# First logits of a two-layer graph network: turned one-hots built from lines of node numbers, eight row buffers, key copies on GpSimd

## What was changed

TensorE now makes, for each tile, a product of the low parts spread over 128 columns with the identity, which leaves in each partition the line of the tile's 128 low parts. ScalarE takes the absolute difference to the partition's own number (`E.lane`), and then relu(1 - difference), which is the turned one-hot. VectorE's comparison is gone. The low parts are cast to bfloat16 on ScalarE two steps ahead. GpSimd copies the node numbers and low parts to `keyS` and `loS`. There are 8 row buffers instead of 4, the loop's body has 8 steps instead of 4, and the lines have two PSUM buffers where the turned one-hots had one. The look-up products and VectorE's three passes stay as they are.

```diff
+        UR = 8
+        rows = tmp("l0_rows", [P, UR, GS, RS], F32)
+        lob = tmp("l0_lob", [P, UR, GS], BF16)
+        dist = tmp("l0_dist", [P, 2, GS, P], BF16)
...
-        psT = pst("l0_psT", [P, GS, P])
+        psL = [pst(f"l0_psL{k}", [P, GS, P]) for k in (0, 1)]
...
+            @block.gpsimd
+                def keys(it, u):
+                    pool.wait_ge(s_in[u], 16 * it + 16)
+                    nc.gpsimd.tensor_copy(E.keyS[:, at(it, u)], rows[:, u, :, 2 * B])
+                    nc.gpsimd.tensor_copy(E.loS[:, at(it, u)], rows[:, u, :, 2 * B + 1]).then_inc(s_keys, 1)
...
-                def turned(par):
+                def lines(u):
                     for j in range(GS):
-                        last = twice(nc, psT[:, j], oh[:, par, j], E)
-                    last.then_inc(s_T, 1)
+                        last = nc.tensor.matmul(psL[u % 2][:, j], bc(lob[:, u, j:j + 1], [P, P]), E.identb[:, :],
+                                                start=True, stop=True)
+                    last.then_inc(s_L, 1)
...
                     if not final:
-                        pe.wait_ge(s_oh, g1 + 1)
+                        pe.wait_ge(s_lo, g1 + 1)
                         pe.wait_ge(s_ohT, g1)
-                        turned(1 - par)
-                    pe.wait_ge(s_ohT, g1)
-                    pe.wait_ge(s_used, g1 + U - 2)
+                        lines((u + 1) % UR)
+                    pe.wait_ge(s_ohT, g1 + 1)
+                    pe.wait_ge(s_used, g1 + UR - 2)
...
-                def copies(it, u):
-                    act.wait_ge(s_T, g1)
-                    act.wait_ge(s_q, g1)
-                    nc.scalar.activation(ohT[:, par], psT[:, :, :], ACT.Copy).then_inc(s_ohT, 1)
-                    act.wait_ge(s_in[u], 16 * it + 16)
-                    nc.scalar.activation(E.keyS[:, at(it, u)], rows[:, u, :, 2 * B], ACT.Copy)
-                    nc.scalar.activation(E.loS[:, at(it, u)], rows[:, u, :, 2 * B + 1], ACT.Copy).then_inc(s_keys, 1)
+                def low(it, u):
+                    act.wait_ge(s_in[u], 16 * it + 16)
+                    nc.scalar.activation(lob[:, u], rows[:, u, :, 2 * B + 1], ACT.Copy).then_inc(s_lo, 1)
+
+                def onehots(it, u, ahead):
+                    par, g1 = u % 2, it * UR + u + 1
+                    if ahead:
+                        low(it + (u + 2) // UR, (u + 2) % UR)
+                    act.wait_ge(s_L, g1)
+                    nc.scalar.activation(dist[:, par], psL[par], ACT.Abs, bias=E.lane[:, 0:1], scale=-1.0).then_inc(s_dist, 1)
                     act.wait_ge(s_q, g1)
+                    act.wait_ge(s_dist, g1)
+                    nc.scalar.activation(ohT[:, par], dist[:, par], ACT.Relu, bias=E.ones[:, 0:1], scale=-1.0).then_inc(s_ohT, 1)
...
-                def onehots(it, u):
-                    dve.wait_ge(s_in[u], 16 * it + 16)
-                    nc.vector.tensor_tensor(oh[:, u % 2], bc(E.iotab[:, None, None, :], [P, GS, 2, B]),
-                                            bc(rows[:, u, :, 2 * B + 1][:, :, None, None], [P, GS, 2, B]),
-                                            ALU.is_equal).then_inc(s_oh, 1)
```

More of the change, by code:

```diff
@@ L946, in pst @@
             return banks(nc, st, name, shape)
-        rows = tmp("l0_rows", [P, U, GS, RS], F32)
-        oh = tmp("l0_oh", [P, 2, GS, 2, B], BF16)
+        UR = 8
+        rows = tmp("l0_rows", [P, UR, GS, RS], F32)
+        lob = tmp("l0_lob", [P, UR, GS], BF16)
+        dist = tmp("l0_dist", [P, 2, GS, P], BF16)
         ohT = tmp("l0_ohT", [P, 2, GS, P], BF16)
@@ L952, in phase_logits0 @@
         dot = tmp("l0_dot", [P, 2, GS, H], F32)
-        psT = pst("l0_psT", [P, GS, P])
+        psL = [pst(f"l0_psL{k}", [P, GS, P]) for k in (0, 1)]
         psQ = [pst(f"l0_psQ{k}", [P, GS, P]) for k in (0, 1)]
[L955 to L958, removed]
+        s_in = [sem(f"l0_in{u}") for u in range(UR)]
+        s_used, s_keys, s_lo, s_L, s_ohT, s_q, s_link, s_dist = (
+            sem("l0_" + k) for k in ("used", "keys", "lo", "L", "ohT", "q", "link", "dist"))
+        n, rest = divmod(NT // GS, UR)
+        assert rest >= 2
         ss = E.ss.rearrange("p (t f) -> p t f", f=RS)
         def at(it, u):
-            return bass.ds(it * (U * GS) + u * GS, GS)
+            return bass.ds(it * (UR * GS) + u * GS, GS)
         with nc.Block() as block:
@@ L967, in load @@
                 def load(it, u):
-                    sp.wait_ge(s_used, it * U + u + 1)
-                    sp.wait_ge(s_keys, it * U + u + 1)
+                    sp.wait_ge(s_used, it * UR + u + 1)
+                    sp.wait_ge(s_keys, it * UR + u + 1)
                     sp.dma_start(rows[:, u], ss[:, at(it, u), :]).then_inc(s_in[u], 16)
                 with sp.Fori(0, n) as it:
-                    for u in range(U):
+                    for u in range(UR):
                         load(it, u)
@@ L976, in _ @@
                     load(n, u)
-                for u in range(U):
+                for u in range(UR):
                     sp.wait_ge(s_in[u], 16 * (n + (u < rest)))
+            @block.gpsimd
+            def _(pool):
+                def keys(it, u):
+                    pool.wait_ge(s_in[u], 16 * it + 16)
+                    nc.gpsimd.tensor_copy(E.keyS[:, at(it, u)], rows[:, u, :, 2 * B])
+                    nc.gpsimd.tensor_copy(E.loS[:, at(it, u)], rows[:, u, :, 2 * B + 1]).then_inc(s_keys, 1)
+                pool.sem_inc(s_keys, UR)
+                with pool.Fori(0, n) as it:
+                    for u in range(UR):
+                        keys(it, u)
+                for u in range(rest):
+                    keys(n, u)
             @block.tensor
             def _(pe):
-                def turned(par):
+                def lines(u):
                     for j in range(GS):
-                        last = twice(nc, psT[:, j], oh[:, par, j], E)
-                    last.then_inc(s_T, 1)
+                        last = nc.tensor.matmul(psL[u % 2][:, j], bc(lob[:, u, j:j + 1], [P, P]), E.identb[:, :],
+                                                start=True, stop=True)
+                    last.then_inc(s_L, 1)
                 def queries(it, u, blocks, final):
-                    par, g1 = u % 2, it * U + u + 1
+                    par, g1 = u % 2, it * UR + u + 1
                     if not final:
-                        pe.wait_ge(s_oh, g1 + 1)
+                        pe.wait_ge(s_lo, g1 + 1)
                         pe.wait_ge(s_ohT, g1)
-                        turned(1 - par)
-                    pe.wait_ge(s_ohT, g1)
-                    pe.wait_ge(s_used, g1 + U - 2)
+                        lines((u + 1) % UR)
+                    pe.wait_ge(s_ohT, g1 + 1)
+                    pe.wait_ge(s_used, g1 + UR - 2)
                     for j in range(GS):
@@ L1003, in _ @@
                 pe.sem_inc(s_q, 2)
-                pe.wait_ge(s_oh, 1)
-                turned(0)
+                pe.wait_ge(s_lo, 1)
+                lines(0)
                 with pe.Fori(0, n) as it:
-                    for u in range(U):
-                        queries(it, u, eight_blocks(nc, PE, E.blkS, it * U + u, E.NB), False)
+                    for u in range(UR):
+                        queries(it, u, eight_blocks(nc, PE, E.blkS, it * UR + u, E.NB), False)
                 for u in range(rest):
-                    queries(n, u, eight_blocks(nc, PE, E.blkS, n * U + u, E.NB), u == rest - 1)
+                    queries(n, u, eight_blocks(nc, PE, E.blkS, n * UR + u, E.NB), u == rest - 1)
@@ L1023, in _ @@
-                act.sem_inc(s_keys, U)
+                def low(it, u):
+                    act.wait_ge(s_in[u], 16 * it + 16)
+                    nc.scalar.activation(lob[:, u], rows[:, u, :, 2 * B + 1], ACT.Copy).then_inc(s_lo, 1)
+                def onehots(it, u, ahead):
+                    par, g1 = u % 2, it * UR + u + 1
+                    if ahead:
+                        low(it + (u + 2) // UR, (u + 2) % UR)
+                    act.wait_ge(s_L, g1)
+                    nc.scalar.activation(dist[:, par], psL[par], ACT.Abs, bias=E.lane[:, 0:1], scale=-1.0).then_inc(s_dist, 1)
+                    act.wait_ge(s_q, g1)
+                    act.wait_ge(s_dist, g1)
+                    nc.scalar.activation(ohT[:, par], dist[:, par], ACT.Relu, bias=E.ones[:, 0:1], scale=-1.0).then_inc(s_ohT, 1)
@@ L1024, in _ @@
+                act.sem_inc(s_ohT, 1)
+                for u in (0, 1):
+                    low(0, u)
                 with act.Fori(0, n) as it:
-                    for u in range(U):
-                        copies(it, u)
+                    for u in range(UR):
+                        onehots(it, u, True)
                 for u in range(rest):
-                    copies(n, u)
+                    onehots(n, u, u + 2 < rest)
             @block.vector
@@ L1032, in _, with logits @@
                 link = Link(dve, s_link)
-                def onehots(it, u):
```

(17 more changed lines are left out.)

## What the kernel has to compute

```python
row, col = (edge_index[0], edge_index[1])        # src, dst
h_keys = jnp.einsum('nhd,hkd->nhk', x, Wk)       # x: 3125 x 4 heads x 16
h_queries = jnp.einsum('nhd,hkd->nhk', x, Wq)
W_k = ssp(edge_attr @ wk1_w + wk1_b) @ wk2_w + wk2_b
keys_j = W_k[:, None, :] * h_keys[col] @ wkl_w + wkl_b
queries_i = h_queries[row]
qk = jnp.sum(queries_i * keys_j, -1) / jnp.sqrt(jnp.float32(DK))
seg_max = jax.ops.segment_max(qk, row, num_segments=N)
ex = jnp.exp(qk - seg_max[row])
...
```

## The kernel as it stood

| | |
|---|---|
| time, median of 3 | 3071.98 us |
| profiled execution's own time | 3067.57 us |
| its span | 3065.8 us |
| granted TensorE clock, mean of the span | 0.639 |
| TensorE busy over the span | 1982.9 us (65%) |
| VectorE busy over the span | 1672.6 us (55%) |
| ScalarE busy over the span | 551.5 us (18%) |
| GpSimd busy over the span | 1311.3 us (43%) |
| first one-hot of the phase starts | at 1424.04 us |
| last pass of the phase (L1049) starts | at 1620.81 us |
| GpSimd busy from 1430 to 1610 us | 0.00 us |

### Profiler output for the unedited kernel

The page is one execution under the profiler, slowest core; times in us unless marked ns, Lnnn a source line. Parts: engine busy times, 40 slices in busy tenths (PEclk is TensorE's granted clock), DMA queues, the critical chain, the costliest instruction groups (busy, mean ns, idle before and its releaser), DMA issues. The chain is left out here.

```text
span 3065.8 us, 47305 instructions
## 1 busy us (share of the span) xinstructions
PE 1982.9 (65%) x12997; PEld 1368.1 (45%) x12998; DVE 1672.6 (55%) x3692; ACT 551.5 (18%) x1243; POOL 1311.3 (43%) x1330
## 2 busy tenths in 40 slices
PE   7747666665367777774774674433644756988997
PEld 3434333432244444443663663323534645764333
DVE  5667666665366666664886654444355566642001
ACT  4603323322011111111330001000000000022221
POOL 2107777777177777772000000777777730000000
PEclk9975555555576666665555875555555555589998
DMA  9961111111333333332550841653333431210000
GB/s 142 266 173 44 37 39 39 38 41 28 144 102 98 101 101 101 100 99 87 160 160 7 273 144 13 171 136 80 100 84 95 103 60 41 61 33 0 0 0 10
DMA packets 142999, 269.19 MB, mean 88 GB/s; under 512 B 50539, under 2 KB 57459, under 8 KB 142692
## 3 DMA queue, kind: packets, MB, share of 16 engines
q1 hardware_dynamic: 83428, 158.27, 18.5%
q0 software_dynamic: 50944, 90.02, 12.8%
q10 hardware_dynamic: 8576, 20.29, 1.7%
HBM read 176.44 MB, written 93.60 MB: 88 GB/s over the span
## 5 line engine op out<-in xcount | busy, mean ns | idle before, releaser
L1626 POOL DMA_INDIRECT y_g<-table,srcI x440 | 434.9, 989 | 237.1 <-issue 133.6
L920 POOL DMA_INDIRECT by_src<-payS,RS_row x440 | 434.2, 987 | 205.0 <-issue 139.0
L2627 POOL DMA_INDIRECT by_dst<-payD,RD_row x416 | 403.1, 969 | 192.1 <-issue 129.4
L1729 PE MATMUL y_ps<-rows,y_val 128*128 x1248 | 285.7, 420 | 60.9 <-DVE y_val L1862 58.5
L1729 PEld LDWEIGHTS y_ps<-rows,y_val 128*128 128x128 f32 x1248 | 272.0, 330 | 96.0 <-issue 96.0
L846 PE MATMUL psKV<-scratch,ohDT 128*128 x1320 | 180.7, 282 | 77.5 <-DVE payS L894 77.5
L1862 DVE SCALAR_TENSOR_TENSOR y_val<-y_nodes,keyD,y_lg 128x128 f32 x624 | 170.9, 346 | 107.4 <-issue 107.4
L846 PEld LDWEIGHTS psKV<-scratch,ohDT 128*128 128x128 bf16 x1320 | 136.0, 104 | 139.2 <-issue 104.3
L2065 PE MATMUL d_ps<-d_hn,d_w1T 128*128 128x448 f32 x448 | 184.1, 557 | 17.8 <-ACT d_hn L2110 17.8
L1381 POOL MEMSET scratch<- 1x3200 f32 x1 | 2.8, 2757 | 400.9 <-POOLq L1228 400.9
L208 PE MATMUL RS_psP<-RS_ohlo,RS_ohhi 128*128 128x512 f16 x448 | 98.0, 389 | 79.6 <-DVE RS_ohlo L195 79.6
(11 more groups left out here) (566 smaller groups left out, 4104.3 us busy)
## 6 DMA issues: line engine op xcount, KB each, us to landing
by_src<-unset POOLq DMA_DIRECT2D x8, 3770.0 KB
l_rows<-by_src SPq DMA_DIRECT2D x58, 520.0 KB, 3.5
a_rows<-by_src SPq DMA_DIRECT2D x58, 520.0 KB, 4.4
rows<-by_dst_h SPq DMA_DIRECT2D x78, 292.0 KB
by_dst_h<-y_g ACTq DMA_DIRECT2D x55, 292.0 KB, 2.3
RS_line<-line_src SPq DMA_DIRECT2D x57, 256.0 KB, 3.3
lineD<-line_dst SPq DMA_DIRECT2D x57, 256.0 KB, 3.5
y_line<-line_dst SPq DMA_DIRECT2D x57, 256.0 KB, 3.5
```

What stands on the lines that cost most here:

```text
L920: nc.gpsimd.indirect_dma_start(out=E.ss_rows, out_offset=bass.IndirectOffsetOnAxis(ap=R.row[:, par, j:j + 1], axis=0), in_=pay[:, par, j, ...
L1626: nc.gpsimd.indirect_dma_start(out=g[:, par, j, :], out_offset=None, in_=E.table1, in_offset=bass.IndirectOffsetOnAxis(ap=E.srcI[:, i * GS ...
L1729: nc.tensor.matmul(psA[u][:, bass.ds(at[WIN + j], 1), 0:V], val[:, u, j], rows[:, u, bass.ds(at[j], 1), 0:V], start=False, stop=False)
L2627: nc.gpsimd.indirect_dma_start(out=E.sd_rows, out_offset=bass.IndirectOffsetOnAxis(ap=R.row[:, par, j:j + 1], axis=0), in_=pay[:, par, j, ...
```

## A guess before measuring

The prediction took VectorE with the loads as the old bound and TensorE at about 3.1 us a step as the next. Saving 12 us, plus 1 us, less 1 us, gave 3060 us; it stated 3059 us, range 3016 to 3072 us.

## Measured

About level: a run takes 0.21% more time than it did.

The kernel after takes 3075.60 us (3070.67 to 3079.98) against 3067.82 us (3063.50 to 3076.11) of the kernel before, medians of 20 runs each. The ratio is 1.0021 with a 95% interval of 1.0015 to 1.0028: it is slower, by 4.6 to 8.6 us.

A forecast was written before the change was run, and what follows sets the result against it.

The forecast's parts named there:

- The bound of the kernel before: In the 58-step phase, VectorE's ring with the loads was said to set the pace of about 3.33 us a step.
- 56.3 us of waiting for rows: VectorE's total stand until rows arrive, read as caused by four buffers leaving a load little time.
- The sum: Over the phase, 58 x (3.33 - 3.12) saves 12 us; 1 us more and 1 us back give 3060 us.
- The next bound: After the change TensorE's own step, about 3.1 us with its block-number fetch, was to bind the phase.
- ScalarE "at about 2.3 us a step": In each step, ScalarE's cast and two passes over 1,024 elements, by 1.02 us each, were to take about 2.3 us.
- its strongest way to end slower: ScalarE's two dependent passes and semaphore hops, or slow GpSimd copies, stretch the step to 3.5 us: 3082 us; slower 0.11.
- The start: Before the first look-up, an earlier first product gives 1 us and ScalarE's longer chain takes 1 us back.
- The clock: Denser work lifts 1.2 to 2.4 GHz in the phase; step about 2.35 us, 55 us saved, 3017 us; chance one in five.

## Looking back

### Why the prediction was wrong

**The measured outcome.** The change made the kernel 0.21% slower. The main cause: it freed VectorE and the loads, but TensorE's sequencer, which fetches eight block numbers a step and computes addresses for 16 products from them, needs 3.23 us a step whatever makes the one-hots, and it has to wait for the new one-hots, which lifts the step to 3.36 us, above the old 3.33 us. With the block numbers fixed the kernel after took 3026.57 us against 3081.59 us of the kernel before, and its mean step fell from 3.36 to 2.34 us. With one of the two ScalarE passes left out the step was 3.24 us. The old kernel with eight row buffers and eight steps in a loop pass, where it had four of each, has 3.23 us and is 0.30% faster than before (0.20 to 0.39%).

**The bound of the kernel before: right, but by a narrow margin.** The prediction named VectorE's comparison with its waits for rows. With fixed blocks the old kernel's time did not change (ratio 0.9996) and its step was 3.31 us instead of 3.33, so the sequencer was not what held it. The prediction read 56.3 us of waiting for rows as part of that pace; 23.4 us of it, 0.43 us a step, lie in the phase from 1430 to 1610 us, and 31.2 us come before its first comparison. The sum did not use the figure, but the room behind this bound looked larger for it.

**The next bound: right engine, size wrong.** The prediction took TensorE's step as 3.12 us, from one step of 3.15 us and its parts, and set it against a mean of 3.33 us that has the loop edges in it. The 3.15 us was among the shortest steps. The mean at this pace is 3.23 us, for the loop edges (the steps in which the loop starts its next pass) take about 3.6 us and many plain steps 3.2 us. So 0.10 us a step was to be had instead of 0.21, and the old kernel with eight buffers and the longer loop pass took just that: its phase is 5.3 us shorter. About half of it comes from having 6 loop edges instead of 13, which the prediction did not count.

**ScalarE "at about 2.3 us a step", so out of the way: the step that failed.** The prediction's sum gave ScalarE's way to the one-hots no cost in the steps. The load was sized well: with the sequencer's work gone ScalarE is the bound at 2.35 us. But a sum of busy time below the step says nothing of when the result is there. From the end of the line products the one-hots take 1.11 + 1.15 us and two short hops, 2.4 us. They are ready about when the next step's line products begin; in two steps in a row around 1500 us it was 0.28 and 0.02 us into them. The sequencer computes no address of a look-up before that: in 46 of 56 steps its first register operation starts within 0.2 us of the end of ScalarE's second pass. Where that is later, fewer addresses are ready when the array comes to the look-ups (3 instead of 5 in these two steps), and the first eight take 0.90 us instead of 0.66. Over the phase it is 0.12 us a step, some 7 us, more than the 5.3 us that buffers and longer loop pass gave. The old kernel's single copy of 1,023 ns was done 1.0 us or more before those products began. The prediction did name ScalarE's two passes in a row as its strongest way to end slower, with a step of 3.5 us; the way came true at 3.36 us, while the other half of that rival, slow GpSimd copies, did not (190 ns each).

The two passes were also put at 1.02 us by the old copy. They take 1,113 and 1,148 ns. The Trainium skill, "ScalarE: Activation LUTs", section "What ACT_TABLE_LOAD costs", gives 186 ns + 0.833 ns an element for a pass with immediates and 280 ns + 0.833 ns with a bias for each partition; for 1,024 elements that is an estimate of 1,039 and 1,133 ns, and the trace agrees within 20 ns: 1,023 ns for the old copy, 1,113 and 1,148 ns for the new passes, which both have such a bias. The Trainium skill, "ScalarE: Activation LUTs", section "Table sets: the hidden batching unit", states that relu, copy and abs are in every table set; the trace agrees, with no table load in the phase.

**The start.** The prediction let an earlier first product and the longer chain of ScalarE cancel, at 1 us each. The first product did come 1.0 us sooner after the first load (3.8 instead of 4.8 us), but from it to the first look-up it took 5.9 us instead of 3.0, so the first look-up came 2.0 us later. With ScalarE's cast for two steps ahead moved behind the first difference pass it came 1.2 us sooner: in the kernel after, ScalarE stands 1.96 us for the third load ahead of that cast.

**The clock.** One chance in five went to a rise to 2.4 GHz through denser work. With fixed blocks TensorE was busy 109.86 of 120 us in this phase, and the granted clock stayed at 0.50, which is 1.2 GHz. That kernel is 55 us faster with a step of 2.35 us, the very figures of this rival, but by another cause: they came from leaving out the sequencer's work. What the step would be at 2.4 GHz with that work in place no run shows.

**The sum.** The prediction had the kernel 13 us faster than the 3071.98 us it started from (a median of 3 runs; that of 20 is 3067.82 us), and it came out 7.8 us slower. Of the 20.8 us between, 6.8 us are the gain in the steps that wasn't there (12.2 against 56 x 0.097 = 5.4 us), 6.7 us the wait for the one-hots (56 x 0.119), and 2.0 us the start. Against the kernel before, the steps: 56 x (3.357 - 3.326) = 1.7 us more; the start 2.0 us; the last step 0.3 us; together the 3.9 us by which the phase grew. The whole kernel lost 4.6 to 8.6 us. Between the two profiled executions another 1.5 us lie in the softmax, but runs of either design have the short and the long form of it (see the last section), so it can't be put down to the change. What else the kernel lost was not located.

### What to carry to other kernels

Before work is moved off a busy engine, find the pace of the engine that comes next, by its mean step with loop edges and not by its best one; here 0.10 us a step was all that stood between the two. Where products take their addresses from registers, look at the sequencer's own instructions: here the address computations and the load of block numbers take 2.9 us of a 3.23 us step one after the other, and the address computations start only once the operands are ready, so the delay from input to result counts for the engine that takes over as much as its busy time. When one part of a change (here the buffers with the longer loop pass) takes away a wait and another adds a delay, time them apart: without the new one-hots the first gained 0.30%. A wait summed over a window may lie ahead of the phase: here 31 of 56 us did.

### What the runs showed of the hardware

- **The sequencer's price of register addresses.** In the last step no other product runs ahead of the look-ups, and the eight take 150 ns each in the mean (1.20 us from 1617.02 to 1618.22 in the kernel before), most of them 133 ns, with a register operation of 55 or 60 ns ahead of each. With fixed blocks, where no such operation is in the trace, they take 71 ns each (1502.03, and the next eight from 1502.60 on); whether it is the sequencer or the array that sets these 71 ns isn't shown.
- **The load of eight block numbers** takes TensorE's sequencer 0.59 us, and TensorE stands about that long in each step. A loop edge lengthens the stretch from the last register operation to the load's end by some 0.37 us (1.16 instead of 0.78 us); with fixed blocks, where ScalarE is the bound, the loop edges don't show in the step.
- **The denser phase stayed at 1.2 GHz.** The busy times of the kernel after with fixed blocks:

```profile
1440.00:1560.00 120.00, 109.86 (x1222) 87.01 (x1223) 78.53 (x151) 115.27 (x154) 16.82 (x106) 0.50 0.78 231
```

- **The loads have more room than the phase uses.** In the same row they move 231 GB/s, against 157 GB/s in the kernel before.
- **The clock later rises at a moment that isn't tied to the program.** In the softmax's last products the granted clock changes, first in the kernel before, then in the kernel after, at the same place of the program:

```profile
1683.00:1687.00 4.00, 1.86 (x16) 1.66 (x15) 1.91 (x3) 1.43 (x1) 0.00 (x0) 1.00 0.00 0
```

```profile
1687.00:1691.00 4.00, 3.25 (x16) 3.07 (x15) 1.91 (x3) 0.04 (x1) 0.00 (x0) 0.63 0.00 0
```

From the softmax's first product to the next phase's first sum it took 71.0 us before and 72.5 us after. The kernel after with one pass had 71.0 us, the kernel before with eight buffers 72.8 us, so this 1.5 us belongs to the execution and not to the change.
